# A second set of key tiles for three of four heads in an attention stage, loaded during the group before

## The diff under test

Three of the four heads get a second key tile, and groups use the two sets in turn; the fourth head has one tile, as before. SyncE issues the keys of the next group for heads 0, 1 and 2 at the start of blocks 4, 7 and 10 of the running group, without a wait, and those of head 3 in the last block, between the first and the second unit, after the last scores of that head. TensorE's loop over all pairs of blocks becomes a loop over pairs of groups that holds two loops over pairs of blocks, one for each set, and the wait values are worked out from two loop variables.

```diff
--- before.py
+++ after.py
@@ -778,11 +778,14 @@
     LAG = 2
     PV_LAG = 6
     T_BANKS = 3
+    AHEAD = 3
+    K_AT = (4, 7, 10)
     FILLS = [6, 6, 5]
     BY_DVE = ((2,), (1, 3))
     with ExitStack() as ctx:
         sb = lambda *a: k.sb(ctx, *a)
-        kst = [sb(f"k_stack{h}", [P, S], F32R) for h in range(HG)]
+        kst = [[sb(f"k_stack{h}_{par}", [P, S], F32R) if par == 0 or h < AHEAD else None for h in range(HG)] for par in range(2)]
+        kst[1][AHEAD:] = kst[0][AHEAD:]
         qst = [sb(f"q_stack{t}", [P, HG, P], F32R) for t in range(2)]
         vt = sb("v_tile", [P, KT, P])
         mask = [sb(f"mask{t}", [P, S], BF16) for t in range(2)]
@@ -825,9 +828,9 @@
             u = (r % 2) * HG + h
             sp.dma_start(unit[u][:], bias_rows[ds((g * HG + h) * S + r * P, P), :]).then_inc(bias_loaded[u], 16)
 
-        def load_k(sp, g, h):
+        def load_k(sp, g, h, par):
             for a in range(4):
-                sp.dma_start(kst[h][a * DH:(a + 1) * DH, :].bitcast(F32),
+                sp.dma_start(kst[par][h][a * DH:(a + 1) * DH, :].bitcast(F32),
                              scr.k[a % 2, ds((g % NHG) * P + h * DH, DH), ds((g // NHG) * S, S)]).then_inc(k_loaded[h], 16)
 
         def load_v(sp, g, c):
@@ -842,12 +845,18 @@
         with nc.Block() as block:
             @block.sync
             def _(sp):
-                def group(g, first, last):
+                def group(g, par, first, last):
                     for r in range(NB):
                         s = g * NB + r
                         to_g, to_r = (g, r + 2) if r + 2 < NB else (g + 1, r + 2 - NB)
                         more = not (last and r + 2 >= NB)
+                        if r in K_AT and not last:
+                            load_k(sp, g + 1, K_AT.index(r), 1 - par)
                         for h in range(HG):
+                            if r == NB - 1 and h == 1 and not last:
+                                for late in range(AHEAD, HG):
+                                    sp.wait_ge(score_ready, (s * HG + late + 1) * 2)
+                                    load_k(sp, g + 1, late, 1 - par)
                             if more:
                                 sp.wait_ge(turned, (s * HG + h) * GRP + GRP)
                                 load_bias(sp, to_g, to_r, h)
@@ -861,25 +870,21 @@
                                 load_q(sp, to_g, to_r, r % 2)
                                 sp.wait_ge(unit_masked, s * HG + HG)
                                 load_mask(sp, to_g, to_r, r % 2)
-                            if not last:
-                                ahead = (r - (NB - 1)) * HG + h
-                                if -3 <= ahead < 1:
-                                    sp.wait_ge(score_ready, ((g * NB + NB - 1) * HG + ahead + 3 + 1) * 2)
-                                    load_k(sp, g + 1, ahead + 3)
 
                 for r in range(2):
                     load_q(sp, 0, r, r)
                     load_mask(sp, 0, r, r)
                     for h in range(HG):
                         if r == 0:
-                            load_k(sp, 0, h)
+                            load_k(sp, 0, h, 0)
                         load_bias(sp, 0, r, h)
                 for c in range(4):
                     load_v(sp, 0, c)
-                group(0, True, False)
-                with sp.Fori(1, B * NHG - 1) as g:
-                    group(g, False, False)
-                group(B * NHG - 1, False, True)
+                group(0, 0, True, False)
+                with sp.Fori(0, B * NHG // 2 - 1) as pair:
+                    group(pair * 2 + 1, 1, False, False)
+                    group(pair * 2 + 2, 0, False, False)
+                group(B * NHG - 1, 1, False, True)
                 for r in range(NB - 2, NB):
                     store_ctx(sp, B * NHG - 1, r)
                 for t in range(2):
@@ -904,17 +909,17 @@
             def _(pe):
                 mm = nc.tensor.matmul
 
-                def scores(s, t, h):
+                def scores(s, g, par, t, h):
                     n = s * HG + h
                     if h == 0:
                         pe.wait_ge(q_loaded[t], (s // 2) * 64 + 64)
-                    pe.wait_ge(k_loaded[h], (s // NB) * 64 + 64)
+                    pe.wait_ge(k_loaded[h], g * 64 + 64)
                     for half in range(2):
                         pe.wait_ge(added[half], n + 1)
                         for c in range(2):
                             cols = slice(half * HALF + c * 512, half * HALF + (c + 1) * 512)
                             at = score_ps[half][:, c * 512:(c + 1) * 512]
-                            last = mm(at, qst[t][:, h, :], kst[h][:, cols], start=True, stop=True)
+                            last = mm(at, qst[t][:, h, :], kst[par][h][:, cols], start=True, stop=True)
                         last.then_inc(score_ready, 1)
 
                 def bank_for(s, idx):
@@ -952,10 +957,10 @@
                                       start=(kt == 0), stop=(kt == KT - 1))
                     last.then_inc(pv_quarter, 1)
 
-                def slot(s0, j, begin, end):
+                def slot(s0, g, par, j, begin, end):
 
                     if not end:
-                        scores(s0 + j // HG, (j // HG) % 2, j % HG)
+                        scores(s0 + j // HG, g, par, (j // HG) % 2, j % HG)
                     m = j - LAG - HG
                     if m % HG == 0 and not (begin and m < 0) and not (end and m >= 0):
                         turn_inverse(s0 + m // HG, (m // HG) % 2)
@@ -966,13 +971,19 @@
                     if not (begin and m < 0) and not (end and m >= 0):
                         weigh(s0 + m // HG, (m // HG) % 2, m % HG)
 
+                def pairs(g, par, first):
+                    with pe.Fori(first, NB // 2) as it:
+                        for j in range(NU):
+                            slot(it * 2 + g * NB, g, par, j, False, False)
                 for j in range(NU):
-                    slot(0, j, True, False)
-                with pe.Fori(1, BLOCKS // 2) as it:
-                    for j in range(NU):
-                        slot(it * 2, j, False, False)
+                    slot(0, 0, 0, j, True, False)
+                pairs(0, 0, 1)
+                pairs(1, 1, 0)
+                with pe.Fori(1, B * NHG // 2) as gp:
+                    for par in range(2):
+                        pairs(gp * 2 + par, par, 0)
                 for j in range(PV_LAG):
-                    slot(BLOCKS, j, False, True)
+                    slot(BLOCKS, B * NHG, 0, j, False, True)
 
             @block.scalar
             def _(act):
```

## The program it belongs to

```python
q = (x @ Wq + bq).reshape(B, S, N_HEAD, HEAD_DIM).transpose(0, 2, 1, 3)
k = (x @ Wk + bk).reshape(B, S, N_HEAD, HEAD_DIM).transpose(0, 2, 1, 3)
v = (x @ Wv + bv).reshape(B, S, N_HEAD, HEAD_DIM).transpose(0, 2, 1, 3)
scores = jnp.einsum('bhqd,bhkd->bhqk', q / math.sqrt(HEAD_DIM), k)
scores = scores + attention_bias            # (2, 16, 2048, 2048) float32
scores = jnp.where(src_mask, -jnp.inf, scores.astype(jnp.float32))
probs = jax.nn.softmax(scores, axis=-1).astype(v.dtype)
ctx = jnp.einsum('bhqk,bhkd->bhqd', probs, v)
```

## The kernel as it stood

| | |
|---|---|
| time, median of 3 runs | 4633.51 us (4616.57 to 4638.69) |
| profiled execution, its own time | 4637.98 us |
| its span | 4636.3 us |
| busy, share of the span: PE / DVE / ACT / POOL | 92% / 60% / 47% / 57% |
| score matmuls of the attention, first and last start | 729.0 to 2938.4 us |
| DMA moved | 937.98 MB, mean 202 GB/s |

### Profiler output for the unedited kernel

One profiled execution on the slowest core, in us unless ns is written; L12 is line 12 of the kernel. 1 busy time (PEld: TensorE's weight loads), 2 busy tenths in 40 slices (PEclk: granted clock), 3 DMA queues, 4 the chain that ended last, 5 costly groups with the idle time before them and its releaser, 6 DMA issues. The chain is left out here.

```text
span 4636.3 us, 102094 instructions
## 1 busy us (share of the span) xinstructions
PE 4245.8 (92%) x36474; PEld 3347.5 (72%) x36474; DVE 2772.4 (60%) x5394; ACT 2199.3 (47%) x3131; POOL 2648.4 (57%) x1000
## 2 busy tenths in 40 slices
PE   3687997999999999998989989778999999999998
PEld 1344885878878787886878778666787788877886
DVE  5554334878878787886868868563444443334433
ACT  3322114878878787886868868521111111111111
POOL 2043005999989999998989989570000016116412
PEclk9587998999999999999999999889999999999999
DMA  6345558899898989989898898571100012002100
GB/s 241 133 163 181 213 208 299 310 305 331 307 322 310 328 313 312 331 305 290 315 293 315 303 301 315 195 241 49 55 27 27 36 54 93 28 34 86 63 33 28
DMA packets 336579, 937.98 MB, mean 202 GB/s; under 512 B 43410, under 2 KB 141714, under 8 KB 266836
## 3 DMA queue, kind: packets, MB, share of 16 engines
q1 hardware_dynamic: 326884, 904.50, 57.0%
q0 software_dynamic: 9584, 32.25, 2.2%
HBM read 808.70 MB, written 127.93 MB: 202 GB/s over the span
## 5 line engine op out<-in xcount | busy, mean ns | idle before, releaser
L896 POOL TENSOR_TENSOR unit<-unit,mask 128x2048 f32<-128x2048 f32 x512 | 2085.3, 4125 | 423.8 <-DMA unit<-in_bias 365.2
L1045 DVE CUSTOM_DVE_ANT_0 unit<-score_ps,unit 128x1024 f32<-128x1024 f32 x1024 | 1213.3, 1223 | 466.5 <-PE score_ps L917 403.8
L988 ACT ACTIVATE unit<-unit,neg_max 128x2048 f32<-128x2048 f32 x512 | 1028.0, 2008 | 18.7 <-DVE neg_max L1052 18.7
L932 PE MATMUL turn_ps<-eye,unit 128*128 128x128 f32 x8192 | 1021.3, 279 | 1.2 <-ACT probs_t L995 0.9
L932 PEld LDWEIGHTS turn_ps<-eye,unit 128*128 128x128 f32 x8192 | 925.6, 143 | 108.9 <-issue 49.0
L995 ACT COPY probs_t<-turn_ps 128x512 f32<-128x512 f32 x1280 | 720.8, 585 | 343.8 <-PE turn_ps L932 343.8
L1532 PE MATMUL ff_fp<-ff_ht,w 128*128 128x512 f32 x3072 | 764.7, 397 | 26.3 <-DVE ff_ht L1639 16.9
L1544 PE MATMUL ff_acc<-w,ff_hid 128*128 128x512 f32 x3072 | 758.5, 396 | 0.0
L917 PE MATMUL score_ps<-k_stack,q_stack 128*128 128x512 f32 x2048 | 631.7, 431 | 119.6 <-DMA k_stack<-k_dram 101.6
L1532 PEld LDWEIGHTS ff_fp<-ff_ht,w 128*128 128x128 f32 x3072 | 574.5, 188 | 170.1 <-DVE ff_ht L1639 17.2
L1544 PEld LDWEIGHTS ff_acc<-w,ff_hid 128*128 128x128 f32 x3072 | 576.9, 188 | 140.4 <-issue 0.3
(11 more groups left out here) (200 smaller groups left out, 3111.4 us busy)
## 6 DMA issues: line engine op xcount, KB each, us to landing
unit<-in_bias SPq DMA_DIRECT2D x512, 1024.0 KB, 7.2
mask<-mask_dram SPq DMA_DIRECT2D x128, 512.0 KB, 4.9
q_stack<-q_dram SPq DMA_DIRECT2D x512, 64.0 KB, 3.1
k_stack<-k_dram SPq DMA_DIRECT2D x128, 256.0 KB, 14.6
mask_dram<-mask_bf SPq DMA_DIRECT2D x32, 512.0 KB, 3.6
x2t<-x2t_dram SPq DMA_DIRECT2D x16, 1024.0 KB, 7.6
q_dram<-qk_parts SPq DMA_DIRECT2D x32, 512.0 KB, 2.8
k_dram<-qk_parts SPq DMA_DIRECT2D x32, 512.0 KB, 2.7
```

What stands on the lines that cost most here:

```text
L896: nc.gpsimd.tensor_tensor(unit[u][:], unit[u][:], mask[r % 2][:], ALU.add).then_inc(unit_masked, 1)
L932: last = nc.tensor.transpose(at[:, kk * P:(kk + 1) * P], src[:, keys], keep.eye[:])
L988: nc.scalar.activation(unit[u][:], unit[u][:], ACT.Exp, bias=neg_max[:, u:u + 1], accum_out=total[:, t, h:h + 1]).then_inc(exp_done, 1)
L1045: nc.vector.tensor_tensor_reduce(out=unit[u][:, cols], in0=score_ps[half][:], in1=unit[u][:, cols], scale=1.0, scalar=LOWEST, op0=ALU.add, ...
```

## A guess before measuring

The prediction took GpSimd's mask addition to pace the attention within a group. Seven changes of group at about 13 us give 91, less 14 kept: 77 off 4633.5, about 4556 us, 4533 to 4594 for 8 times in 10.

## Timing with the edit

New time over old: 0.9838, so faster.

| | before | after |
|---|---|---|
| time, median | 4636.10 us (4616.57 to 4644.16, 4 runs) | 4555.85 us (4554.37 to 4566.30, 4 runs) |
| ratio, 95% interval | | 0.9838 [0.9804, 0.9872] |
| span of the profiled execution | 4636.3 us | 4552.7 us |

The account below looks back on a forecast made before the run.

Parts of the forecast that it names:

- GpSimd's mask addition sets the pace, so that its waits at a change of group can be won: Attention inside a group of heads: GpSimd's mask addition paces it, eight in a row taking 32.62 us, 4.08 each.
- A change of group costs about 13 us, seven cost 91: Attention, changes of group: seven at about 13 us, between TensorE's and GpSimd's loss, give 91 us to win.
- The fourth head's load and the loads of the values still cost 2 us at each change, 14 in all: Changes of group: the fourth head's load and the small-packet value loads may keep 2 us each, 14 in all.
- One load alone does not reach GpSimd, because it went idle only 21.6 us into the burst: Mid-group key loads: one alone should not reach GpSimd, first idle 21.6 us after the burst began, with three loads queued.
- the loss of 6 us at each of 21 loads: Mid-group key loads disturb the bias stream: 126 us back against 91, ending at about 4669 us; chance of slower 0.03.
- longer wait arithmetic in the loop: TensorE's loop: longer wait arithmetic would add to the loss from mid-group key loads; no size given.

## Afterwards

### Why the prediction was right

**The main cause.** The time fell by 80 us (ratio 0.9838, or 59 to 91 us by its interval) because the key loads of the next group no longer come as one late burst. With the second tiles and the new loops kept, but the four loads issued at their old moments, the kernel took 4658.5 us, 0.6% more than before; with the three early loads issued together at block 4, 4595.7 us; spread over blocks 4, 7 and 10, 4555.9 us. Without any key load after the first group the attention was no shorter than with the spread loads (2110.9 against 2109.9 us). The second tile matters because it lets a load start at any moment, not by itself.

**GpSimd's mask addition sets the pace, so that its waits at a change of group can be won.** Right. Its additions took 2085.3 us before and 2085.2 after; its waits for bias and mask in the attention fell from 117.8 to 20.1 us, 97.7 less, and the attention became shorter by 99.5. TensorE's waits for keys were nearly as long (87.2 to 0.4 us), but the two are one loss seen on two engines and must not be added. TensorE is close behind: catching up after a burst it ran 16 slots in 64.68 us, 4.04 each, against GpSimd's 4.07 for a unit, so a faster mask addition alone could win no more than some 15 us here (an estimate, 512 x 0.03).

**A change of group costs about 13 us, seven cost 91.** Right in kind, slightly low: 99.5 / 7 is 14.2 us. The prediction called 13 a value between TensorE's and GpSimd's loss, but its own rows give 66.7 / 5 = 13.3 and 81.7 / 5 = 16.3, both above it.

**The fourth head's load and the loads of the values still cost 2 us at each change, 14 in all.** This term, for which the prediction named no row, was too large. All of TensorE's waits for keys after the start come to 0.4 us, and of GpSimd's 20.1 us 11.9 lie in the first transfers of the stage. The fourth head's single tile costs nothing that can be seen: four slots are enough for a load that comes alone.

**One load alone does not reach GpSimd, because it went idle only 21.6 us into the burst.** Right: with the spread loads GpSimd waited 8.2 us for masks in the whole attention, 5.9 without any key load, and the loss of 6 us at each of 21 loads, which the prediction named as the way to the other side, did not come. But the reason covers only how late the wait starts, and the danger was closer than the prediction said. Three loads in a row, issued some eleven blocks before their use, made GpSimd wait 7.6 us on average for the mask behind them, in each group; in the burst that was followed it too went idle 21.6 us after the first load (1109.60 - 6.03 - 1081.93). Of the 107 us by which the attention shrank from the old moments (2217.6 us) to the spread ones (2109.9), 63 came with asking early and then 44 with spreading. Against the kernel before, asking early in one burst won 29 us (ratio 0.9937).

**What the prediction left out.** The new structure costs something behind the attention. The feed-forward stages, whose source is the same, took 14.7 us more (1470.2 against 1455.5 us), most of it in two stalls of TensorE of 5.9 us each, in which it waited for no recorded event. The prediction spoke only of longer wait arithmetic in the loop, and of no other stage. So it hit 4556 partly by luck: 22.5 us more than forecast were won in the attention (99.5 against 77), and 17.8 were lost between its last scores and the end (14.7 in the feed-forward, 3.1 ahead of it). That it hit within 1 us is luck as well: the kernel before, from whose 4633.5 us it counted, ran in 4609 to 4661 us.

**Why the stalls come** is not settled. They stand in all four kernels with the new TensorE program and not in the one before; the queue that carries instructions moved 86 packets (1.41 MB) in each of the four and 39 (0.64 MB) before; their distances (191.5 us in the feed-forward, 526.9 in the attention, two groups each) fit the two jumps back of a loop that runs three times over a pair of groups. That points at loading of code after a jump. But the loop of the first feed-forward stage runs three times over a pair of groups too and shows no such stall, and no kernel was run with the code moved or the loop unrolled. The Trainium skill, "Runtime: NRT & Kernel Launch", section "Instruction fetch mechanics", says that a taken branch to code outside the small window held by the engine stalls until that code has been fetched. The places of the stalls here agree with that, but no run shows that it is the cause. By these rows a stall took 3.80 and 5.36 us in the attention and 5.9 in the feed-forward; with the four key loads at their old moments, around the same changes of group, it took 7.91 and 9.94 in the attention.

### What to carry to other kernels

When a stage loses time at a boundary, ask two things of the loads that the boundary triggers: how far ahead they can be asked for, and what stands behind them in the queue. Double a buffer for the freedom to choose the moment, then spread the loads so that each fits into the slack of the steady stream; a buffer whose load comes alone may not need doubling at all. And when a loop is split or nested, look at the stages that were not touched as well: here 17.8 of the 99.5 us won were given back behind the attention.

### What the runs showed of the hardware

A small transfer issued behind a burst on the same queue lands late: the mask behind twelve key loads, one bias and four query loads let its reader start 17.7 us after its issue, against a median landing of 5.4 us. The Trainium skill, "DMA: Bandwidth & Descriptors", section "Queues, rings and completion order", says that each DMA engine takes the descriptors of a ring in order. The late mask agrees with this. The burst itself was slow: 259 GB/s at a DMA share of 0.99, where the stream with spread loads moved 339 GB/s at 1.00. Whether that comes from the number of key loads or from their shape (parts of 32 partitions) was not tested.

A pause of TensorE can cost more than its length: with the loads at their old moments, the first four score matmuls after the 6.16 us wait for keys took 2.07 us, at a granted clock of 0.57 (1306 to 1313 us), against 1.18 to 1.20 with the clock at 1.00. In the 20 us around the old change of group the granted clock was 0.76, a mean between its levels of 1.2 and 2.4 GHz, and TensorE was busy for only 10.79 of them; in the same place after, it was 1.00.
